# Moving one half row of the state scan from tile 1 to tile 0, with evictions and row splits reordered

**Trace summary.** One profiled execution on the slowest core, in us unless ns is written; L12 is line 12 of the kernel. 1 busy time (PEld: TensorE's weight loads), 2 busy tenths in 40 slices (PEclk: granted clock), 3 DMA queues, 4 the chain that ended last, 5 costly groups with the idle time before them and its releaser, 6 DMA issues.

```text
span 425.6 us, 6367 instructions; the slowest of 8 cores (422.4 to 425.6 us)
## 1 busy us (share of the span) xinstructions
PE 395.3 (93%) x2268; PEld 263.4 (62%) x2268; DVE 290.7 (68%) x492; ACT 260.4 (61%) x594; POOL 237.6 (56%) x133
## 2 busy tenths in 40 slices
PE   8989879779999989999998989999999999899997
PEld 4423445547758567775867877445444457687776
DVE  5653588798999999999998797901664036834641
ACT  1868566668788796887879686433373442724312
POOL 0183285885898999989899985400321014240520
PEclk9987989969999999999999999999999999999999
DMA  7620105314045340011539272000000000000000
GB/s 201 205 51 1 53 25 127 133 41 171 2 136 143 118 149 14 26 26 37 69 132 291 55 248 87 1 0 2 0 0 0 2 1 0 2 2 14 12 2 25
DMA packets 17117, 27.67 MB, mean 65 GB/s; under 512 B 1903, under 2 KB 11950, under 8 KB 17086
## 3 DMA queue, kind: packets, MB, share of 16 engines
q1 hardware_dynamic: 17086, 27.27, 21.8%
HBM read 25.66 MB, written 0.56 MB: 62 GB/s over the span
## 4 chain that ended last, share of the span: by engine, by line
PE 65%; DVE 20%; ACT 6%; issue 5%; POOL 1%; DMA 1%; SPq 0%; DVEq 0%; ACTq 0%; POOLq 0%
PE ps L1793 34%; PE ps L611 26%; DVE one_st L1245 9%; DVE one_y L1203 2%; PE ps L734 2%; ACT L250 2%; DVE one_st L1163 2%; PE ps L620 2%; DVE one_hid L1412 1%; ACT one_scratch L888 1%; PE ps L1801 1%; DMA one_xs<-one_xf 1%; ACT one_in_w L888 1%; DVE two_osq L2056 1%; DVE one_xf L1163 1%
## 5 line engine op out<-in xcount | busy, mean ns | idle before, releaser
L1498 POOL TENSOR_TENSOR one_st<-one_brow,one_xa 128x1024 f32<-128x1024 f32 x32 | 75.3, 2357 | 11.8 <-DMA one_brow<-rows_b 8.0
L1245 DVE TENSOR_TENSOR_SCAN one_st<-ps,one_st 128x512 f32<-128x512 f32 x64 | 74.5, 1205 | 1.6 <-ACT ps L888 1.6
L1513 POOL TENSOR_TENSOR one_y<-one_y,one_st 128x1024 f32<-128x1024 f32 x29 | 68.5, 2363 | 2.3 <-DVE one_st L1163 2.3
L611 PE MATMUL ps<-one_wqkv,one_hT 128*128 128x512 f32 x96 | 48.7, 634 | 1.4 <-ACT one_sm L888 1.4
L888 ACT ACTIVATE ps<-one_dt 128x512 f32<-128x512 f32 x64 | 37.3, 601 | 12.1 <-DVE one_st L1245 12.1
L611 PEld LDWEIGHTS ps<-one_hid,one_w 128*128 128x128 f32 (+1 forms) x352 | 40.0, 188 | 6.1 <-ACT one_hid L888 3.8
L611 PE MATMUL ps<-one_hid,one_w 128*128 128x128 f32 (+1 forms) x352 | 41.2, 276 | 2.1 <-ACT one_hid L888 0.9
L250 ACT ACT_TABLE_LOAD x26 | 33.4, 1283 | 5.2 <-PE ps L1793 3.9
L888 ACT ACTIVATE one_sm<-ps,one_nmax 128x256 f32<-128x256 f32 (+1 forms) x64 | 27.6, 456 | 12.6 <-DVE one_nmax L1321 12.6
L1163 DVE TENSOR_TENSOR one_st<-one_st,ps 128x1024 f32<-128x1024 f32 x29 | 35.1, 1214 | 0.3
L2212 POOL TENSOR_TENSOR two_ogg<-two_og,two_gate 128x512 f32<-128x512 f32 x8 | 11.9, 1496 | 38.1 <-DVE two_og L2056 38.1
(11 more groups left out here) (223 smaller groups left out, 850.1 us busy)
## 6 DMA issues: line engine op xcount, KB each, us to landing
one_brow<-rows_b SPq DMA_DIRECT2D x16, 256.0 KB, 3.8
one_wqkv<-in_L_ffn_wqkv SPq DMA_DIRECT2D x2, 1536.0 KB, 10.6
one_w<-in_ffn_w SPq DMA_DIRECT2D x2, 1364.0 KB
one_in_w<-in_L_attn_in_w SPq DMA_DIRECT2D x1, 1024.0 KB, 8.6
one_wo<-in_L_ffn_wo SPq DMA_DIRECT2D x2, 512.0 KB, 4.8
one_w<-in_L_ffn_w SPq DMA_DIRECT2D x2, 512.0 KB
two_wq<-in_L_attn_Wq SPq DMA_DIRECT2D x1, 1024.0 KB, 6.7
two_w1t<-in_W_turned SPq DMA_DIRECT2D x1, 1024.0 KB, 9.2
```

Source lines behind the costliest of these rows:

```text
L611: return pe.matmul(out, lhsT, rhs, start=first, stop=last)
L1245: nc.vector.tensor_tensor_scan(s, decay[:, i % 2, :], s, 0.0, ALU.mult, ALU.add).then_inc(scanned, 1)
L1498: nc.gpsimd.tensor_tensor(st[:, slot:slot + 2, :], row, xa[:, 2 * half:2 * half + 2, :], ALU.mult)\
L1513: nc.gpsimd.tensor_tensor(rows, rows, st[:, slot:slot + 2, :], ALU.add).then_inc(y_added, 1)
```

**Starting point.**

| What | Value |
|---|---|
| Time, median of 3 runs | 428.6 us (428.52 to 428.9) |
| Profiled execution, its own time | 427.42 us |
| Its span, slowest core (others 422.4 to 422.9) | 425.6 us |
| Busy share PE / DVE / ACT / POOL | 93% / 68% / 61% / 56% |
| Chain that ended last: PE / DVE / ACT / issue | 65% / 20% / 6% / 5% |
| Scan of one chunk on DVE (L1245), x64 | 1205 ns |
| Product or sum of two chunks on DVE (L1163, 128x1024), x29 | 1214 ns |
| Row maxima of tile 1 begin | 66.79 us |
| GpSimd scaling of tile 2's q and k | 76.18 to 80.53 us |
| The last three instructions of `split_rows` | 46.81, 47.26, 47.55 us (0.42, 0.28, 0.68) |
| First pair of score banks of tile 0 complete on PE | 47.63 us |
| Idle of DVE in tile 0 before its first scan, before the residual add | 1.58, 0.84 us |
| Sixteen score matmuls of a pair of banks, tile 1; tile 2's first | 1.16; 2.00 us |
| Granted TensorE clock, 75 to 90 us; 90 to 105; 105 to 120 | 0.93; 0.85; 1.00 |

**Reference program.**

```python
xa = silu(conv(xn @ in_w))                      # 512 tokens, INNER = 512
dt = clip(softplus((xa @ dtr_w) @ dt_w), 0.001, 0.1)
a_bar = exp(dt[..., None] * -(arange(16) + 1))  # decays of 16 states
dt_mean = dt.mean(axis=2)
bx = dt_mean * B * xa
h = a_t * h + bx_t;  y = sum over n of h * C    # scan over time, 16 states
x = x + (y * silu(z)) @ out_w + ffn(xn)
# ffn: 2 blocks of windowed attention (8 heads, window 128) and a gated MLP
```

**Change tried.** Tile 0 carries half rows 0 to 2 at B, C, D (before: two, at C and D), tile 1 half rows 3 to 5 at A, B, D (before: four). From tile 2 on nothing moves. In tile 0 the first decays are written before the exponentials; in tiles 0 and 1 ScalarE takes the turned sums before the decays of B, and in tile 0 takes q and k before those of C; VectorE weighs half row B before it scales the attention output. VectorE adds two chunks of dt, so that the mean has three matmuls for four, and the last three instructions of the split stand behind tile 0's row maxima.

```diff
--- before.py
+++ after.py
@@ -298,7 +298,8 @@
     return ATT[g - 2] if g >= 2 else None
 
 
-POINTS = [ATT[0] + (part,) for part in "CD"] + [tile + (part,) for tile in ATT[1:] for part in "ABCD"]
+POINTS = [ATT[0] + (part,) for part in "BCD"] + [ATT[1] + (part,) for part in "ABD"]
+POINTS += [tile + (part,) for tile in ATT[2:] for part in "ABCD"]
 POINTS += [("tail", i) for i in range(2)]
 HALF_AT = {point: j for j, point in enumerate(POINTS)}
 HALVES = 2 * NS
@@ -476,6 +477,7 @@
     taps_ready = sem("taps_ready")
     e_ready = sem("e_ready")
     dt_ready = sem("dt_ready")
+    steps_added = sem("steps_added")
     b_stored = sem("b_stored")
     b_loaded = [sem(f"b_loaded_{i}") for i in range(2)]
     c_split = sem("c_split")
@@ -656,10 +658,11 @@
 
         def ssm_mean():
             bank = MB.claim(pe, ("mean",))
-            for c in range(IC):
+            for c in range(2, IC):
                 pe.wait_ge(dt_ready, c + 1)
-                last = mm(bank[0:32, :], mean_w[:], dt[:, c, :], c == 0, c == IC - 1)
-            close(last, MB)
+                mm(bank[0:32, :], mean_w[:], dt[:, c, :], c == 2, False)
+            pe.wait_ge(steps_added, 1)
+            close(mm(bank[0:32, :], mean_w[:], turned[:], False, True), MB)
 
         def ssm_row(point):
 
@@ -845,7 +848,7 @@
             turn_p(l, t, range(2, PAIRS))
             if ahead:
                 project(*ahead, names[2])
-            ssm_row((l, t, "B"))
+            ssm_row((l, t, "A" if g == 1 else "B"))
             if behind(g):
                 ffn_hidden(*behind(g))
             if g == 0:
@@ -1018,6 +1021,8 @@
             ahead = ATT[g + 1] if g + 1 < TILES else None
             if ahead and ahead[0]:
                 features(*ahead)
+            if g == 0:
+                write_decays(0)
             for p in range(PAIRS):
                 exps(p)
             if keys_first(g):
@@ -1041,11 +1046,10 @@
                 if g:
                     inverse_deviation(*ATT[g - 1])
                 values(*ahead)
+                take_sums(g)
             decays((l, t, "B"))
             if g == 1:
                 normal_rows(*ATT[g - 1])
-            if g == 0:
-                write_decays(0)
             if behind(g):
                 ffn_gates(*behind(g))
             tables.hold(ACT.Exp)
@@ -1053,20 +1057,27 @@
                 inverse_deviation(*ATT[g - 1])
             elif not keys_first(g):
                 inverse_norms(g + 1)
-            src = FB.filled(act, ("rb", l, t))
-            if g:
-                FB.filled(act, ("wo",) + ATT[g - 1])
-            free(run(oT[:], split3(src, FC), ACT.Copy), FB)
+            if g > 1:
+                take_sums(g)
             if not ahead:
                 normal_rows(*ATT[g - 1])
+            if g == 0:
+                turned_qk(*ahead)
             decays((l, t, "C"))
             if ahead and g > 1:
                 normal_rows(*ATT[g - 1])
-            if ahead:
+            if ahead and g:
                 turned_qk(*ahead)
             if g:
                 ffn_features(*ATT[g - 1])
             decays((l, t, "D"))
+
+        def take_sums(g):
+
+            src = FB.filled(act, ("rb",) + ATT[g])
+            if g:
+                FB.filled(act, ("wo",) + ATT[g - 1])
+            free(run(oT[:], split3(src, FC), ACT.Copy), FB)
 
         def widen_sums(g):
 
@@ -1218,15 +1229,23 @@
                 nc.vector.tensor_scalar(dt[:, c, :], dt[:, c, :], LEAST_RATE, MOST_RATE, ALU.max, ALU.min)\
                     .then_inc(e_ready, 1)
 
+        def add_steps():
+
+            dve.wait_ge(dt_ready, 2)
+            tt(turned[:], dt[:, 0, :], dt[:, 1, :], ALU.add).then_inc(steps_added, 1)
+
         def mean_rows():
             FB.emptied(dve, ("BCR",))
             tt(rates_in[0:32, :], rates_in[0:32, :], MB.filled(dve, ("mean",))[0:32, :], ALU.mult)\
                 .then_inc(MB.emptied_sem["dve"], 1)
 
         def split_rows():
-            rows, part = rates_in[32:64, :], rounded[:, 0, :]
+            rows = rates_in[32:64, :]
             chain(nc.vector.tensor_copy(bc3[32:64, 0, :], rows))
             chain(tt(left, rows, bc3[32:64, 0, :], ALU.subtract))
+
+        def split_rest():
+            part = rounded[:, 0, :]
             chain(nc.vector.tensor_copy(part, left))
             nc.vector.tensor_copy(bc3[0:32, 0, :], part)
             tt(bc3[64:96, 0, :], left, part, ALU.subtract).then_inc(c_split, 1)
@@ -1320,6 +1339,8 @@
                 bank = split3(FB.filled(dve, ("s", l, t, p)), 2)
                 nc.vector.tensor_reduce(nmax[:, p, :], bank[:, :, lo:], AX, ALU.max, negate=True)\
                     .then_inc(smax_ready, 1)
+            if g == 0:
+                split_rest()
             scans((l, t, "A"))
             FB.emptied(dve, ("s", l, t, PAIRS - 1))
             nc.vector.reciprocal(rsum[:], rsum[:]).then_inc(rinv_ready, 1)
@@ -1338,7 +1359,8 @@
             if ahead and not keys_first(g):
                 rotate(*ahead, 1)
                 least_squares(*ahead)
-            if g == 1:
+            if g < 2:
+                weigh_states((l, t, "B"))
                 normalize_out(l, t)
             if behind(g):
                 hidden(*behind(g), 0)
@@ -1346,8 +1368,8 @@
             if behind(g):
                 for b in range(1, HIDDEN_BANKS):
                     hidden(*behind(g), b)
-            weigh_states((l, t, "B"))
-            if g != 1:
+            if g > 1:
+                weigh_states((l, t, "B"))
                 normalize_out(l, t)
             weigh_states((l, t, "C"))
             if behind(g):
@@ -1439,6 +1461,7 @@
         clip_rates()
         rotate(0, 0, 1)
         least_squares(0, 0)
+        add_steps()
         mean_rows()
         split_rows()
         for l, t in ATT:
```

**Effect.** Run time went down by 1.6%.

| What | Before | After |
|---|---|---|
| Time, median of 6 runs | 428.47 us | 421.72 us |
| Profiled execution, its own time | 427.42 us | 421.68 us |
| Its slowest core; median of its eight cores | 425.6; 422.8 us | 419.9; 417.6 us |

The ratio of the two is 0.9844, with a 95% interval of 0.9824 to 0.9863: the kernel became 1.6% faster, 6.8 us by the medians and 5.7 us by the two profiled executions. In this and the later sessions some executions ran with cores of a die at a granted clock of 0.82 to 0.95 and took 18 us longer or more, one of the six of the kernel after (443.36 us; the median without it is 421.68 us) among them, and all times, medians and stretches from here on are of executions and cores without that.

What follows compares the result with a forecast made beforehand. A loop of dependences across the engines sets the time, VectorE where state scans queue in it; tile 2's maxima 5.3 us earlier and 0.5 us from TensorE's pace gave 428.6 - 5.8 = 422.8 us, range 421.0 to 425.5.

Steps and rivals of the forecast that it cites:

- Tile 1: Second attention tile: output scaled by 82.0, scans to 84.3, add to 84.7, tile 2's maxima at 85.9, 5.3 us earlier.
- The opening: Before tile 0's row maxima: shorter mean (0.9 us) and three splits moved behind the maxima start these 1.5 us earlier.
- Tile 0: First attention tile: third half row adds 3.4 us on VectorE, partly filling idle time; tile 1's maxima only 0.2 us earlier.
- The 0.5 us returned by the clock: Scores of tile 2: TensorE, which stood 1.91 and 0.65 us and then worked slower, may return another 0.5 us.
- Nothing given back later: Tile 2 on: unchanged, GpSimd keeps about 4.5 us of slack, so the 5.8 us shift should last.
- The bad case, 431 us: Tile 0 lengthens by its whole 3.4 us, GpSimd's 4.3 us of scaling holds tile 1, 1 us returns; slower: 0.04.

**Why the prediction was right.**

The prediction was 422.8 us, in a range of 421.0 to 425.5; 421.72 us were measured, against 428.47 before. The main cause: the kernel's first tiles are set by the queue of work on VectorE, and tile 1 of the eight attention tiles lost one pair of scans and one product there, while the wait of 2.07 us in front of the scaling of its output was filled. Tile 1, from its row maxima to those of tile 2, went from 24.43 to 19.17 us on every core. With the half row left where it was, and all else changed, tile 1 took 22.7 us and the kernel 424.66 us; with the half row moved and nothing else changed, but for the decays that it needs, the kernel took 424.50 us for 427.94.

- **Tile 1 (held).** The prediction had the output scaled by 82.0 us, the add over at 84.7 and tile 2's maxima at 85.9 instead of 91.23. The trace of the slowest core has 82.4, 85.0 and 86.12. Of the 5.26 us by which the tile is shorter, 3.5 are the half row that left and 1.8 the order: with the old order put back the wait of 2.07 us came back, and the product, which now fills it, stood behind it; tile 1 took 21.06 us, and the kernel 425.28 us in its one execution, 3.6 more than with all of the change. That is more than tile 1 lost: on its two slowest cores VectorE also waited over 1.5 us in tile 0 for TensorE's slower matmuls, which the prediction did not foresee.
- **The opening (right in kind, size off).** It foresaw 1.5 us for the first maxima. From a fixed instruction to the first maxima the four quickest cores took 9.11 us before and 7.98 after, 1.1 less, the next three 9.49 and 8.1, 1.4 less, and the last one, the core that was read, 10.08 and 8.61, 1.5 less. For the shorter mean it counted 0.9 us, and TensorE's turn of q and k behind it came 0.58 us sooner. The term that was missing: the addition that replaces a matmul runs beside a sum on GpSimd, which lengthens from 2.35 to 2.82 us, so that the turn waits 0.20 us for GpSimd. "It fits in VectorE's idle time" was true and not enough. With the opening undone the kernel took 423.06 us, with all else in place.
- **Tile 0 (held on the core that was read, not on the others).** The prediction took 3.4 us of extra work against 1.5 of gain and some idle time, had tile 0 last 19.8 us (46.8 to 66.6) and tile 1's maxima come 0.2 us earlier. It lasts 19.7 on all cores. The core that it was read from had its TensorE at a granted clock of 0.64 from 61 to 65 us, and its tile 0 took 18.52 us; five of the eight cores took 17.58. On those tile 0 grew by 2.1 us, to 19.69, and tile 1's maxima came 0.6 to 1.0 us later. On the core read, the forecast was near: 28.60 us from the fixed instruction before, 28.30 on the slowest core after.
- **The 0.5 us returned by the clock (right in kind, size off).** The prediction let TensorE, which stood before the scores of tile 2 and then worked more slowly, return 0.5 us. Tile 2 took 26.15 to 26.4 us on five of eight cores before and 25.3 on all after, 0.8 us or more on those and nothing on the three that had taken 25.3 before. TensorE had stood 1.91 us and then run at a granted clock of 0.55; after, it does not stand there and has 1.00.
- **Nothing given back later (held).** Tiles 3, 5 and 6 last the same to 0.03 us, and the span after tile 7's maxima is within 208.4 to 209.9 us in both kernels. GpSimd's idle time before tile 3's scaling is 4.51 us, for 4.53.
- **The bad case, 431 us, did not come up.** It had tile 0 lengthen by 3.4 us and GpSimd hold tile 1. Tile 0 grew by at most 2.1 us, and GpSimd stood idle for 2.34 us before tile 2's scaling. Its sum, 428.6 + 3.4 - 1, also left out the 1.5 us of the opening.
- **The last 1.1 us.** Slowest core against slowest core the forecast of 5.8 us met 5.7 (425.6 to 419.9), and so closely by luck: from the fixed instruction to tile 2's maxima they differ by 5.6 us for the 5.3 foreseen, in tile 2 by 0.8 for 0.5, and the core after began this stretch 0.5 us later and lost 0.1 in tile 4. The medians differ by 6.8, since the profiled execution before, 427.42 us, was quicker than the median of its kernel, 428.47. Five executions of the kernel before in a later session had slowest cores of 425.6 to 426.7 us and times 1.7 to 1.9 us over those. The kernel before had two places at which TensorE's clock fell on some cores and lengthened the path, in tile 0 and at the scores of tile 2; after, it does not fall at the second, and VectorE's queue covers the first. That this is all of the difference was not shown.

The clock's share is read from the rows, and a page of the Trainium skill bears on it: "TensorE: Matmul & The Clock Gate", in the section "What's actually happening", names two states of the clock, 1.2 and 2.4 GHz, set by how busy the engine has been, and says that the point of transition varies. The traces agree: the same eight output matmuls took 1.89 us on one core and 3.58 on another, a factor of 1.9, and after the same wait of 2.51 us one core kept its clock and another did not. "SBUF — State Buffer", in the section "Who interferes with whom", says that a VectorE instruction with both inputs in SBUF contends with a GpSimd instruction that reads SBUF, and that whichever issues first keeps the shared ports for its whole instruction. The trace agrees in kind: the addition, both of whose inputs lie there, started 0.07 us ahead and kept its 0.68 us, and GpSimd's sum took 0.47 us more, somewhat less than the 0.61 us for which the addition still ran.

**What to carry to other kernels.**

Where an engine that runs in program order sets the length of a stage, count its queue stage by stage, and move work to the stage in which it still waits: a unit of 3.5 us cost at most 2.1 us in one tile here and gave 3.5 in the next. Work that is ready belongs in front of an instruction that waits: putting one product there, and having the awaited sums copied earlier, took 1.9 us out of one tile. An order is made for a load: with two half rows left in tile 0 the new order made VectorE wait 1.90 us there. Read a stage on all cores before sizing it: the slowest core's trace had one tile 0.9 us longer than five of its seven neighbours, because of the clock, and with the opening alone its gain of 1.1 us was lost, on seven of eight cores, to slow matmuls behind it, which VectorE's longer queue covers in the kernel after.

**What the runs showed of the hardware.**

- A sum on GpSimd of 128 x 1024 float32 takes 2.35 us, and 2.82 us when a VectorE addition of two tensors of 128 x 512 runs beside it (24 cores of three kernels without the addition, 32 of four with it); row maxima and products that read the banks of TensorE did not lengthen it in tiles 1 and 2 (2.35 to 2.38 us).
- After the same wait of 2.51 us TensorE had a granted clock of 1.00 on one core and 0.62 on another of the same execution, worth 1.6 us over the next sixteen instructions. It made tile 0 either 17.58 or about 18.5 us long in the kernel before, and nothing between; with VectorE as the limit it was 19.69 or 19.70 on all eight cores. In this place it fell on 30 of 32 cores of the kernels with the shorter opening and on 12 of 28 of those without; no run shows why.
